# A leaky ReLU moved from a VectorE step into ScalarE's eviction, in a graph attention and mixture-of-experts kernel

### What does this kernel compute?

```
x = x + gnn(layernorm(x), adj)            # x: 8 x 2048 x 128
x = x + ffn(layernorm(x))

gnn(h):  Wh = h @ W, cut into blocks of 64 positions
         e = leaky(Wh @ a, 0.2)
         scores = softmax(adj_block * e)          # 64 x 64 in each block
         out = scores @ Wh
         y = leaky(out @ W1 + b1, 0.01)           # leaky(x, a) = x if x >= 0 else a * x
         y = leaky(y @ W2 + b2, 0.01)
         z = (y @ W3 + b3) + out
         return layernorm(z) * ln_g + ln_b

ffn(x):  w = softmax(mean(x, axis=0) @ Wr + br)   # 8 experts
         h = relu(bn(x @ W1[e] + b1[e]))
         h = relu(bn(h @ W2[e] + b2[e]))
         return sum over e of w[e] * (h @ Wo[e] + bo[e])
```

### What does the change do?

ScalarE's two evictions become `Prelu` with the bias and alpha = 0.01, and release the next matmul themselves. The eight VectorE steps and their two semaphores go. The branches for `BIAS_ON_PE`, an empty tuple, go too; they made no instructions. The orders of PE and POOL are unchanged; ACT keeps its order with `lin1` and `lin2` renamed; DVE keeps its order without the eight entries.

```
# ScalarE
-                if name == "lin1":
+                if name == "leaky1":
                     act.wait_ge(s.mlp1_done, g + 1)
                     if g >= 2:
                         act.wait_ge(s.mlp2_done, g - 1)
-                    act.activation(mlp1[g % 2][:, :], bank("a", g)[:, :], ACT.Identity, bias=b1_col
-                                   ).then_inc(s.mlp1_linear, 1)
+                    act.activation(mlp1[g % 2][:, :], bank("a", g)[:, :], ACT.Prelu, bias=b1_col, alpha=MLP_ALPHA
+                                   ).then_inc(s.mlp1_ready, 1)
...
-                    act.activation(mlp2[g % 2][:, :], bank("a", g)[:, :], ACT.Identity, bias=b2_col
-                                   ).then_inc(s.mlp2_linear, 1)
+                    act.activation(mlp2[g % 2][:, :], bank("a", g)[:, :], ACT.Prelu, bias=b2_col, alpha=MLP_ALPHA
+                                   ).then_inc(s.mlp2_ready, 1)
# VectorE
-                        dve.wait_ge(s.mlp1_linear, sum(k not in BIAS_ON_PE for k in range(g + 1)))
-                        dve.scalar_tensor_tensor(mlp1[g % 2][:, :], mlp1[g % 2][:, :], MLP_ALPHA, mlp1[g % 2][:, :],
-                                                 ALU.mult, ALU.max).then_inc(s.mlp1_ready, 1)
...
-                        dve.wait_ge(s.mlp2_linear, sum(k not in BIAS_ON_PE for k in range(g + 1)))
-                        dve.scalar_tensor_tensor(mlp2[g % 2][:, :], mlp2[g % 2][:, :], MLP_ALPHA, mlp2[g % 2][:, :],
-                                                 ALU.mult, ALU.max).then_inc(s.mlp2_ready, 1)
# DVE_ORDER, its start
-    fleaky.2 bn2 weigh.2 leaky1.0 probs.1 scales1 probs.2 leaky2.0 pt.1 pt.2 stats_z.0 gain.0 x1.0 stats_c.0
-    leaky1.1 e1_lo.0 x1n.0 leaky1.2 leaky2.1 e1_lo.1 x_lo.0 feat.0 leaky2.2 stats_z.1 logit.0 gain.1 rw.0 xw.3
+    fleaky.2 bn2 weigh.2 probs.1 scales1 probs.2 pt.1 pt.2 stats_z.0 gain.0 x1.0 stats_c.0
+    e1_lo.0 x1n.0 e1_lo.1 x_lo.0 feat.0 stats_z.1 logit.0 gain.1 rw.0 xw.3
```

More of the change, by code:

```diff
@@ L39 @@
 RANGE_1 = 2.0 ** -5
-BIAS_ON_PE = ()
 class Signals:
@@ L50, in __init__ @@
         self.mlp2_ready = new("mlp2_ready")
-        self.mlp2_linear = new("mlp2_linear")
         self.x1t_ready = new("x1t_ready")
@@ L113, in __init__ @@
         self.exp_done = new("exp_done")
-        self.mlp1_linear = new("mlp1_linear")
         self.shift_ready = new("shift_ready")
@@ L191, in build @@
         rows_sb = sb("rows_sb", [NE, 4 * P])
-        b1_row, b2_row = rows_sb[0:1, 2 * P:3 * P], rows_sb[0:1, 3 * P:4 * P]
         bo_row, b3_rows = rows_sb[:, 0:P], rows_sb[0:3, P:2 * P]
@@ L274, in build @@
                 ("c", 0): F[0], ("c", 1): F[2], ("c", 2): F[2], ("c", 3): F[0]}
-        MLP2_READ = [(s.mlp2_ready, g + 1) if g in BIAS_ON_PE
-                     else (s.mlp2_linear, sum(k not in BIAS_ON_PE for k in range(g + 1))) for g in range(G)]
+        MLP2_READ = [(s.mlp2_ready, g + 1) for g in range(G)]
         FREE = {("c", 0): MLP2_READ[0], ("a", 3): (s.x1t_ready, 1), ("c", 3): MLP2_READ[3],
@@ L377, in stage @@
                     mm.then_inc(s.mix_done, 1)
[L378 to L382, removed]
                 if name == "mlp1":
                     pe.wait_ge(s.mix_ready, g + 1)
-                    pe.matmul(bank("a", g)[:, :], ww1, mix[g % 2][:, :], start=(g not in BIAS_ON_PE), stop=True
+                    pe.matmul(bank("a", g)[:, :], ww1, mix[g % 2][:, :], start=True, stop=True
                               ).then_inc(s.mlp1_done, 1)
-                if name == "bias2":
-                    pe.wait_ge(s.mlp1_ready, g + 1)
-                    pe.matmul(bank("a", g)[:, :], b2_row, per_chunk(ones[0:1, :]), start=True, stop=False)
                 if name == "mlp2":
                     pe.wait_ge(s.mlp1_ready, g + 1)
-                    pe.matmul(bank("a", g)[:, :], w2, mlp1[g % 2][:, :], start=(g not in BIAS_ON_PE), stop=True
+                    pe.matmul(bank("a", g)[:, :], w2, mlp1[g % 2][:, :], start=True, stop=True
                               ).then_inc(s.mlp2_done, 1)
@@ L525, in stage @@
                         act.wait_ge(s.mlp2_done, g - 1)
-                    act.activation(mlp1[g % 2][:, :], bank("a", g)[:, :], ACT.Identity, bias=b1_col
-                                   ).then_inc(s.mlp1_linear, 1)
-                if name == "lin2":
+                    act.activation(mlp1[g % 2][:, :], bank("a", g)[:, :], ACT.Prelu, bias=b1_col, alpha=MLP_ALPHA
+                                   ).then_inc(s.mlp1_ready, 1)
+                if name == "leaky2":
                     act.wait_ge(s.mlp2_done, g + 1)
@@ L676, in stage @@
                                       ).then_inc(s.pt_ready, 1)
[L677 to L680, removed]
-                                                 ALU.mult, ALU.max).then_inc(s.mlp1_ready, 1)
-                    else:
-                        dve.wait_ge(s.mlp1_linear, sum(k not in BIAS_ON_PE for k in range(g + 1)))
-                        dve.scalar_tensor_tensor(mlp1[g % 2][:, :], mlp1[g % 2][:, :], MLP_ALPHA, mlp1[g % 2][:, :],
[L685 to L689, removed]
-                                                 ALU.mult, ALU.max).then_inc(s.mlp2_ready, 1)
-                    else:
-                        dve.wait_ge(s.mlp2_linear, sum(k not in BIAS_ON_PE for k in range(g + 1)))
-                        dve.scalar_tensor_tensor(mlp2[g % 2][:, :], mlp2[g % 2][:, :], MLP_ALPHA, mlp2[g % 2][:, :],
-                                                 ALU.mult, ALU.max).then_inc(s.mlp2_ready, 1)
                 if name == "stats_z":
@@ L880 @@
 ACT_ORDER = order("""
-    w_copy fx.0 exp.0 fx.1 e1_abs wa_copy fx.2 mix.0 exp.1 lin1.0 exp.2 lin2.0 e1_cols.0 mix.1 e1_cols.1 mix.2
-    lin1.1 e1_hi.0 lin1.2 lin2.1 e1_hi.1 xt.0 lin2.2 h1.0 h1.1 ex.0 h2_relu.0 h1.2 rw_t.0 h2_relu.1 h1.3 h1.4
+    w_copy fx.0 exp.0 fx.1 e1_abs wa_copy fx.2 mix.0 exp.1 leaky1.0 exp.2 leaky2.0 e1_cols.0 mix.1 e1_cols.1 mix.2
+    leaky1.1 e1_hi.0 leaky1.2 leaky2.1 e1_hi.1 xt.0 leaky2.2 h1.0 h1.1 ex.0 h2_relu.0 h1.2 rw_t.0 h2_relu.1 h1.3 h1.4
     h2_relu.2 route.0 h2_relu.3 h1.5 x1n.1 h2_relu.4 h2_relu.5 h1.6 xt.1 h1.7 h2_relu.6 h1.8 h1.9 h1.10 h2_relu.7
     h1.11 h2_relu.8 ex.1 exp.3 h2_relu.9 h1.12 y_bias.0 h2_relu.10 rw_t.1 h1.13 h2_relu.11 x1t.0 route.1 y_bias.1
-    x1n.2 h1.14 x1t.1 mix.3 h2_relu.12 xt.2 h1.15 lin1.3 h2_relu.13 ex.2 h1.16 h1.17 h1.18 h2_relu.14 lin2.3
+    x1n.2 h1.14 x1t.1 mix.3 h2_relu.12 xt.2 h1.15 leaky1.3 h2_relu.13 ex.2 h1.16 h1.17 h1.18 h2_relu.14 leaky2.3
     h2_relu.15 h2_relu.16 h1.19 rw_t.2 h1.20 h2_relu.17 h1.21 h2_relu.18 route.2 h2_relu.19 h1.22 y_bias.2 x1n.3
@@ L892 @@
     steady w_centre b3 stats_a.0 a_wide fleaky.0 weigh.0 consts bn probs.0 stats_a.1 pt.0 fleaky.1 stats_a.2 weigh.1
-    fleaky.2 bn2 weigh.2 leaky1.0 probs.1 scales1 probs.2 leaky2.0 pt.1 pt.2 stats_z.0 gain.0 x1.0 stats_c.0
-    leaky1.1 e1_lo.0 x1n.0 leaky1.2 leaky2.1 e1_lo.1 x_lo.0 feat.0 leaky2.2 stats_z.1 logit.0 gain.1 rw.0 xw.3
+    fleaky.2 bn2 weigh.2 probs.1 scales1 probs.2 pt.1 pt.2 stats_z.0 gain.0 x1.0 stats_c.0
+    e1_lo.0 x1n.0 e1_lo.1 x_lo.0 feat.0 stats_z.1 logit.0 gain.1 rw.0 xw.3
     fsum.3 x1.1 stats_c.1 h2.0 shift.1 stats_z.2 h2.1 h2.2 h2.3 x_lo.1 stats_a.3 h2.4 h2.5 feat.1 logit.1 h2.6
     gain.2 weigh.3 rw.1 x1.2 h2.7 probs.3 stats_c.2 pt.3 shift.2 out.0 h2.8 h2.9 h2.10 h2.11 x_lo.2 feat.2 logit.2
-    leaky1.3 h2.12 leaky2.3 rw.2 h2.13 stats_z.3 gain.3 x1.3 h2.14 h2.15 stats_c.3 shift.3 h2.16 h2.17 out.1 h2.18
+    h2.12 rw.2 h2.13 stats_z.3 gain.3 x1.3 h2.14 h2.15 stats_c.3 shift.3 h2.16 h2.17 out.1 h2.18
     h2.19 h2.20 x_lo.3 h2.21 feat.3 h2.22 logit.3 h2.23 rw.3 out.2 h2.24 h2.25 h2.26 h2.27 h2.28 h2.29 h2.30 h2.31
```

### What did one profiled run look like?

The page is one execution under the profiler, slowest core; times in us unless marked ns, Lnnn a source line. Parts: engine busy times, 40 slices in busy tenths (PEclk is TensorE's granted clock), DMA queues, the critical chain, the costliest instruction groups (busy, mean ns, idle before and its releaser), DMA issues.

```text
span 131.6 us, 1823 instructions; the slowest of 8 cores (130.8 to 131.6 us)
## 1 busy us (share of the span) xinstructions
PE 125.8 (96%) x534; PEld 65.4 (50%) x534; DVE 83.7 (64%) x285; ACT 82.2 (62%) x184; POOL 27.1 (21%) x33
## 2 busy tenths in 40 slices
PE   5999997999999999999999999999999999999990
PEld 2655962774763444354457444464454454444530
DVE  1868999998999696959719250389666340173242
ACT  3118775483657899497858794556692852875430
POOL 3035690034011253520150300011300000300030
DMA  4999400000000000000002000000010000020002
GB/s 105 192 303 315 183 7 0 0 0 0 0 0 0 5 2 0 0 0 0 0 0 80 0 5 0 0 0 2 0 77 2 2 0 5 0 80 0 0 0 80
DMA packets 2041, 4.76 MB, mean 36 GB/s; under 512 B 232, under 2 KB 488, under 8 KB 2032
## 3 DMA queue, kind: packets, MB, share of 16 engines
q1 hardware_dynamic: 2016, 4.64, 11.6%
q10 hardware_dynamic: 16, 0.02, 0.0%
HBM read 3.61 MB, written 1.05 MB: 35 GB/s over the span
## 4 chain that ended last, share of the span: by engine, by line
PE 82%; DVE 12%; issue 2%; ACT 1%; POOL 1%; DVEq 0%
PE Y L489 21%; PE Z L480 21%; PE Z L466 6%; PE Z L470 5%; PE Z L467 5%; PE Y L361 4%; PE F L392 2%; PE F L409 2%; PE F L404 2%; PE F L445 1%; PE F L416 1%; DVE stat_a L604 1%; ACT scores L514 1%; PE F L440 1%; PE F L434 1%
## 5 line engine op out<-in xcount | busy, mean ns | idle before, releaser
L480 PE MATMUL Z<-h,e 128*128 128x512 f32 x64 | 32.6, 595 | 0.0
L489 PE MATMUL Y<-h,eo 128*128 128x512 f32 x64 | 31.7, 598 | 0.0
L595 ACT ACTIVATE h_relu<-Z,t_col,s_col 128x512 f32<-128x512 f32 x32 | 24.3, 772 | 7.8 <-PE Z L480 6.5
L588 ACT ACTIVATE h<-Z,t_col,s1u_col 128x512 f32<-128x512 f32 x32 | 24.2, 772 | 6.7 <-PE Z L470 6.7
L809 DVE TENSOR_TENSOR h<-h_relu,route 128x512 f32<-128x512 f32 x32 | 21.1, 688 | 9.7 <-ACT h_relu L595 6.5
L480 PEld LDWEIGHTS Z<-h,e 128*128 128x128 f32 x64 | 11.8, 190 | 8.6 <-issue 6.2
L489 PEld LDWEIGHTS Y<-h,eo 128*128 128x128 f32 x64 | 11.4, 190 | 9.1 <-issue 6.5
L361 PE MATMUL Y<-steady 128*128 128x512 bf16 x39 | 11.4, 439 | 1.5 <-DVE steady L792 1.5
L852 POOL TENSOR_TENSOR residual<-residual,y_bias 128x512 f32<-128x512 f32 x4 | 5.1, 1266 | 36.0 <-ACT residual L550 36.0
L466 PE MATMUL Z<-x_hi,e_hi 128*128 128x512 f16 x32 | 12.2, 382 | 0.0
L467 PE MATMUL Z<-x_hi,e_lo 128*128 128x512 f16 x32 | 12.1, 379 | 0.0
(11 more groups left out here) (161 smaller groups left out, 186.0 us busy)
## 6 DMA issues: line engine op xcount, KB each, us to landing
tok_in<-in_tok_dram SPq DMA_DIRECT2D x3, 384.0 KB, 9.8
out_dram<-out_sb SPq DMA_DIRECT2D x4, 256.0 KB, 2.0
e1t<-in_e1t_dram SPq DMA_DIRECT2D x1, 512.0 KB, 8.1
e<-in_e_dram SPq DMA_DIRECT2D x1, 512.0 KB, 9.3
eo<-in_eo_dram SPq DMA_DIRECT2D x1, 512.0 KB, 10.4
packed<-in_pack_dram SPq DMA_DIRECT2D x1, 265.0 KB, 5.3
tok_in<-in_tok_dram SPq DMA_DIRECT2D x1, 256.0 KB, 3.1
packed<-in_pack_dram SPq DMA_DIRECT2D x1, 168.5 KB, 2.9
```

Source lines behind the costliest of these rows:

```text
L480: pe.matmul(Z2[:, i % 2, :], e2[:, e, :], h1[d][:, :], start=True, stop=True).then_inc(s.z2_done, 1)
L489: pe.matmul(Y[:, :], eo[:, e, :], h2[d][:, :], start=(e == 0), stop=(e == NE - 1)).then_inc(s.y_done, 1)
L588: act.activation(h1[d][:, :], Z1[:, i % 2, :], ACT.Relu, bias=t_col[:, 0, e:e + 1], scale=s1u_col[:, e:e + 1]).then_inc(s.h1_ready, 1)
L595: act.activation(h2_relu[i % RELU_DEPTH][:, :], Z2[:, i % 2, :], ACT.Relu, bias=t_col[:, 1, e:e + 1], scale=s_col[:, 1, e:e + 1]).then_inc ...
```

### How fast was the old version?

| | |
|---|---|
| median of 3 runs | 133.41 us (133.31 to 133.73) |
| profiled execution: its own time; its span | 133.44 us; 131.6 us |
| spans of the 8 cores | 130.8 to 131.6 us |
| PE busy | 125.8 us, 96% of the span |
| DVE busy | 83.7 us, 64% |
| ACT busy | 82.2 us, 62% |
| POOL busy | 27.1 us, 21% |
| L480 and L489, the f32 matmuls of L2 and L3 | 32.6 and 31.7 us of PE |
| L693, the VectorE step of `leaky2`, x4 | 2.7 us, 684 ns each |

### What was predicted before the run?

VectorE's in-order queue was taken to bound the kernel before 36 us, packed TensorE after. Gains of 0.6 + 0.3 + about 0.05 made 0.9 to 1.0 us: 133.4 - 0.9 = 132.5 us, range 131.9 to 133.2.

### Faster or slower?

New time over old: 0.9913, so faster.

The changed kernel takes 132.42 us (median, lowest 132.2), the kernel before 133.57 us in the same comparison. The ratio is 0.9913, with a 95% interval of 0.9897 to 0.9929: faster by 1.16 us (133.57 x 0.0087). Executions in which one die or one core was disturbed are left out of every ratio here, but not out of the medians.

A forecast was written before the change was run, and what follows sets the result against it.

The forecast's parts named there:

- The packed expert stage gives nothing: From 36 us TensorE is busy without a gap; taking three of the eight leaky steps off VectorE there buys nothing.
- The eviction costs the same as a parametric ReLU, with no table switch: ScalarE's eviction of 0.67 us should take about the same as a parametric ReLU, adding no work on ScalarE.
- The way to 136.3 us by eight switches: If Prelu and Exp share no activation table, ScalarE makes about eight 1.28 us switches; chance of slower 0.10.
- The wait of 0.97 us is not all gain, because the softmax products stand behind the step: TensorE's wait for group 0's first leaky step goes; its third MLP matmul, at 24.64 us, comes 0.5 to 0.6 earlier.
- The second wait is worth its 0.30 us: TensorE's wait at 31.88 us goes, since the eviction alone then releases that matmul: 0.30 us.
- The gain moves on with group 0's chain of normalisations: Group 0's third MLP matmul moves forward 0.5 to 0.6 us, and with it the normalisations the first expert matmul needs.
- 0.30 plus 0.05: Ahead of the first expert matmul: 0.30 us for the second wait, about 0.05 for other small stalls.

### Why the forecast time held, and where its terms were off

**What made the kernel faster.** The kernel went from 133.57 to 132.42 us, ratio 0.9913 (0.9897 to 0.9929), because TensorE reached the first matmul of the expert stage 1.14 us earlier, counted from the last VectorE step ahead of the change, and everything behind that matmul took as long as before. Two stalls of TensorE in the attention ahead of it make up the gain. One came from group 0's leaky steps, mostly because they stood ahead of the softmax products in VectorE's queue: with only these on ScalarE the gain at the first expert matmul was 0.59 us. The other was the wait of group 1's second MLP matmul for the result of its leaky step: with only groups 1 and 2 on ScalarE the gain was 0.57 us. The forecast was 132.5 us, in a range of 131.9 to 133.2.

**"The packed expert stage gives nothing": right.** With group 3's two steps put back on VectorE the kernel took 132.38 us, and the first expert matmul stayed in its place (35.23 against 35.24 us). In all eight kernels 95.2 to 95.3 us lie between that matmul and the end of the span, so what is won ahead of it is carried to the end whole.

**"The eviction costs the same as a parametric ReLU, with no table switch": right.** It took 0.67 us in both traces, and there was one table load of 1283 ns in each. The way to 136.3 us by eight switches did not occur.

**"The wait of 0.97 us is not all gain, because the softmax products stand behind the step": right in kind, too large in size.** The forecast gave group 0's third MLP matmul 0.5 to 0.6 us; it gained 0.48. An idle VectorE step of the same size, put back in the same place with nobody waiting for it, took 0.37 of these away again, so most of this half is VectorE's queue. It is less than the step's 0.60 us slot, because group 2's softmax product then waits for ScalarE's exponential, and 0.11 belongs to the second leaky step, for which the third matmul had waited directly.

**"The second wait is worth its 0.30 us": the term that was mis-sized.** It was worth nearly 0.6. The profile prints 0.30 us of idle time, but the distance between the starts of the two matmuls shrank from 1.32 to 0.87 us, which is 0.45. The matmul behind the stalled one then follows after 0.95 instead of 1.06 us, another 0.11; in these traces the matmul behind a stalled one starts about 0.1 us later than behind one that did not wait. The same 0.09 to 0.10 us was saved behind group 0's third matmul (0.90 us to the next start instead of 0.99). With eight idle steps on VectorE, one at each place of a leaky step, 0.69 of the 1.14 us remained: this part was waiting for results, not VectorE's load.

**"The gain moves on with group 0's chain of normalisations": not what carried it.** Behind group 0's third MLP matmul TensorE had no idle time up to the first expert matmul in the trace after (11.00 us busy of 11.00 from 24.2 to 35.2), and before only the 0.30 of the second wait. Group 0's normalised tile was finished at 33.91 us before and 32.91 after, and TensorE came to it only at 34.25 and 33.05. So TensorE's own packed order carried the gain, and the chain had 0.34 us to spare before, 0.14 after.

**The errors offset each other in part, and that is luck.** The gain was 0.48 us for 0.6, and 0.66 for 0.30 plus 0.05, in sum 1.14 for about 0.95. The forecast time lies within 0.1 us of the measured one in part because the kernel before took 133.57 us in the comparison and not the 133.4 from which the forecast set out.

### What carries over to other kernels?

Moving a step off a busy in-order engine can pay twice: at what waits for the step's result, and at what stands behind it in the queue. A copy of the step that nobody waits for, put in its place, separates the two. To measure a gain of half a microsecond, count from the last step ahead of the change: that distance was the same on all eight cores within 0.02 us, where the times of the kernel before ran from 133.31 to 133.78 us. Read a stall of TensorE from the starts of the matmuls around it and compare with a stretch where the same matmuls run unstalled, not from the printed idle time. When a part of a change is worth half, check that the next hidden step doesn't become a wait: two of the eight steps gave 0.76 of 1.14 us here, not the 0.95 that the separate gains had suggested.

### What did the runs show of the hardware that was not expected?

GpSimd's power of a 128x4 tile (`rstd_c` of group 0, the reciprocal root in a layer normalisation) takes 1.01 us, but 1.38 us when a leaky step runs on VectorE beside it. It was 1.38 in the kernel before, with only group 0 on ScalarE, and with eight idle steps; it was 1.01 in the five kernels where `e_lo`, which reads one of its two inputs from PSUM, ran there instead. The leaky step reads the same SBUF tile as both inputs. Two more places in the kernel before show that it need not be a leaky step, and that the order of the starts matters:

```profile
16.64 1.01 POOL L844 TENSOR_TENSOR rstd_a<-ve_a,neg_half 128x4 f32<-128x4 f32 x1 [1.25 <-DVE ve_a L611]
16.67 0.45 DVE L653 TENSOR_TENSOR scores<-tok_in,factor 128x256 f32<-128x256 f32 x1
...
49.02 1.89 DVE L809 TENSOR_TENSOR h<-h_relu,route 128x512 f32<-128x512 f32 x3
49.19 1.39 POOL L844 TENSOR_TENSOR rstd_b<-ve_b,neg_half 128x4 f32<-128x4 f32 x1 [1.52 <-DVE ve_b L611]
```

Both VectorE steps read two SBUF tiles. The expert stage's product `h` began 0.17 us ahead of the power, as the leaky step had, and the power took 1.39 us; the score product began 0.03 us behind it, and the power took 1.01. All eight traces show the same at both places. A busy VectorE alone is not enough either: the power of group 0 at 27.42 us took 1.02 us though VectorE was in the middle of `gained`, which reads PSUM. The Trainium skill, GPSIMD Engine Reference, section 1. Specifications, says that GpSimd shares its SBUF interfaces with VectorE and meets contention from VectorE instructions with two SBUF inputs; the runs agree, with 0.37 us for one such meeting, in which the VectorE step was already under way when the power began. In the kernel before it cost nothing, as the tile that waited for it was ready 0.34 us before TensorE came to it. With eight idle steps the slack was gone, and the transposes of that tile lost 0.08 us, nearly all of the 0.09 by which the idle steps beyond the first moved the first expert matmul.
